# Weight halves stored in one piece each: a two-layer decoder on eight cores

## The chip, the cores and the metric

The kernel runs on all 8 cores of one Trainium2 chip, each core on its own item of the batch. Four cores make a die (0 to 3, 4 to 7). The metric is the device time in microseconds (us) of the slowest core, as the median of several executions. Every core holds its own copy of all inputs, weights among them, in HBM.

## What is computed

Every core has one sequence `x` of 256 rows and 512 columns and a context of the same shape. Six blocks follow each other, each as `x = x + block(layernorm(x))`:

```
x = x + L0_attn(layernorm(x))        # causal attention, 16 heads of 32
x = x + L0_xattn(layernorm(x), ctx)  # softmax over features, no weights
x = x + L0_ffn(layernorm(x))         # gated MLP, 2048 wide, fp8
x = x + L1_attn(layernorm(x))        # attention without mask
x = x + L1_xattn(layernorm(x), ctx)  # by heads, no weights
x = x + L1_ffn(layernorm(x))         # 8 experts of 352 (2 per row) and a shared one of 704
```

The weights are float32 in HBM. The attention and expert weights are split on the chip into a bfloat16 upper part and a bfloat16 rest; the MLP weights are cast to fp8.

## The kernel before

All matrices lie with 128 rows on the 128 partitions. The weights come in 30 loads (`LOADS`), in the order of their use, and each load fills one of four slots of the tile `stage` (`SLOTS = 4`):

- loads 0 to 3: `attn_w` of the first attention (query, key, value, output), 2048 floats per partition, so 1 MB each;
- loads 4 to 11: `mlp_w`, 3072 floats per partition (`STAGE_W`), 1.5 MB each;
- loads 12 to 15: `attn_w` of the second attention;
- loads 16 to 29: `moe_w`, the experts, 3072 floats per partition.

Each load is fetched as two halves of its columns, with a DMA and a semaphore (`w_in`) each: 512 KB for a half of an attention load, 768 KB for the others. That makes 60 DMAs of weights, all issued by SyncE (SP) on one queue, in program order, in `load_sync`. A DMA of load n waits until the same half of load n - 4 has been converted. At the start the order is x (two DMAs), the first half of load 0, the query and key bias, the first half of load 1, the second halves of both, load 2, the output bias (one row of 4 KB broadcast to all partitions), the context, load 3, the transposed context `ctx_t`, `gate_w`, and then the loads 4, 5, ...

In HBM the host (`lay_out`) has put one load after the other, and in a load one row per partition. So a half is 128 pieces with a gap after each: pieces of 4 KB at a pitch of 8 KB for `attn_w`, and of 6 KB at 12 KB for `mlp_w` and `moe_w`.

ScalarE (ACT) waits for a half (`wait_landed`) and writes its upper part (`convert_scalar`, L432), or casts it to fp8 (L434). VectorE (DVE, L443) or GpSimd (POOL, L454) then subtracts it to get the rest. Which of them does it, and when, is written out by hand: `PLANS` has for each phase and engine a string of steps, in which `L121` is half 1 of load 12, `T` takes a transposed tile, `P` a projection, `E` and `e` exponentials. The engines work their strings in order, so a conversion whose half has not landed also holds back what comes after it on ACT. The steps of the first phase on ACT begin `T0 T1 L000 L010 P00 ...`. In the MLP phase they begin `L110 T0 T1 L111 f00 L120 f01 q0`. TensorE (PE) waits for converted halves (L758 and L766 project in attention, L1187 is the MLP's gating product, L1563 and L1576 are the experts).

The two lines that the DMA of a half comes from:

```
half = slice(part * w // 2, (part + 1) * w // 2)
sp.dma_start(m.stage[:, n % SLOTS, half], source[:, half]).then_inc(s.w_in[n % SLOTS][part], 16)
```

Of the kernel before, what the change touches and what calls it, by code (L numbers as in the profile page):

```python
# [15 lines left out]
P = 128  # L16
# [32 lines left out]
STAGE_W = 2 * TILE_W  # L49
SLOTS = 4  # L50
MLP_LOADS = (KC * 2 * HID + HJ * H) // STAGE_W
# [351 lines left out]
def converted(s, n, part):  # L403
    return s.lo[n % SLOTS][part], n // SLOTS + 1


def wait_converted(eng, s, n):
    for part in range(2):
        eng.wait_ge(*converted(s, n, part))
# [47 lines left out]
def load_sync(sp, m, s, dram, out):  # L457

    xr = dram["x"].rearrange("(i p) d -> i p d", p=P)

    def load(n, parts=range(2)):
        name, at, w = LOADS[n]
        source = dram[name][at[0], at[1]] if name == "attn_w" else dram[name][at]
        for part in parts:

            if n >= SLOTS and w == LOADS[n - SLOTS][2]:
                sp.wait_ge(*converted(s, n - SLOTS, part))
            elif n >= SLOTS and part == 0:
                wait_converted(sp, s, n - SLOTS)
            half = slice(part * w // 2, (part + 1) * w // 2)  # L470
            sp.dma_start(m.stage[:, n % SLOTS, half], source[:, half]).then_inc(s.w_in[n % SLOTS][part], 16)

    for i in range(NT):
        sp.dma_start(m.x[:, i, :], xr[i]).then_inc(s.x_in[i], 16)
    load(0, [0])
    sp.dma_start(m.bias_qkv[:, :, :], dram["attn_bqkv"]).then_inc(s.bias_qkv_in, 16)
    load(1, [0])
    for n in range(2):
        load(n, [1])
    load(2)  # L480
    sp.dma_start(m.bias_o[:, :, :], dram["attn_bo"].partition_broadcast(P)).then_inc(s.bias_o_in, 16)
    sp.dma_start(m.context[:, :, :], dram["ctx"].rearrange("(i p) d -> p i d", p=P)).then_inc(s.context_in, 16)
    load(3)
    sp.dma_start(m.ct[:, :, :], dram["ctx_t"]).then_inc(s.context_t_in, 16)
    sp.dma_start(m.gate_w[:, :, :], dram["gate_w"]).then_inc(s.gate_w_in, 16)
    for n in range(4, MOE0 + 2):
        load(n)

    sp.wait_ge(s.sel_ready, 1)
    for part in (1, 2):  # L490
        sp.dma_start(m.selreg[part * E:(part + 1) * E, :], m.selreg[0:E, :]).then_inc(s.sel_copied, 16)
    for n in range(MOE0 + 2, len(LOADS)):
        load(n)
    outr = out.rearrange("(i p) d -> i p d", p=P)
    for i in range(NT):
        sp.wait_ge(s.x_done, NT * 5 + i + 1)
        sp.dma_start(outr[i], m.x[:, i, :]).then_inc(s.out_done, 16)
    sp.wait_ge(s.out_done, 16 * NT)
# [1270 lines left out]
def lay_out(inputs):  # L1769

    a = {k: np.asarray(v) for k, v in inputs.items()}

    def rows(w):
        return w.reshape(w.shape[0] // P, P, w.shape[1]).transpose(1, 0, 2)

    def column_halves(w):
        return w.reshape(P, KC, 2, H // 2).transpose(0, 2, 1, 3)

    def kinds(w):
        four = [rows(w[:, k * H:(k + 1) * H]) for k in range(4)]  # L1780
        return np.stack([(column_halves(x) if k < 2 else x).reshape(P, KC * H) for k, x in enumerate(four)])

    def by_kind(w):
        return w.reshape(w.shape[0], H // HD, 3, HD).transpose(0, 2, 1, 3).reshape(w.shape[0], 3 * H)

    b0 = by_kind(a["L0_attn_b_qkv"][None])[0]
    b1 = np.concatenate([a["L1_attn_bq"], a["L1_attn_bk"], a["L1_attn_bv"]])
    w0 = np.concatenate([by_kind(a["L0_attn_w_qkv"]), a["L0_attn_w_out"]], 1)
    w1 = np.concatenate([a["L1_attn_Wq"].T, a["L1_attn_Wk"].T, a["L1_attn_Wv"].T, a["L1_attn_Wo"].T], 1)
    gating = rows(np.concatenate([a["L0_ffn_w_gating"][0], a["L0_ffn_w_gating"][1]], 1)).reshape(P, KC * 2 * HID)  # L1790
    mlp = np.concatenate([gating, rows(a["L0_ffn_w_linear"]).reshape(P, HJ * H)], 1)

    def hidden_rows(shared, routed):

        return np.concatenate([np.pad(shared, ((0, SHARED_TILES * P - shared.shape[0]), (0, 0))), routed.reshape(-1, H)])

    up1 = hidden_rows(a["L1_ffn_sw1"], a["L1_ffn_w1"])
    up2 = hidden_rows(a["L1_ffn_sw2"], a["L1_ffn_w2"])
    down = hidden_rows(a["L1_ffn_sw3"].T, a["L1_ffn_w3"].transpose(0, 2, 1))
    tiles = []  # L1800
    for t in range(TILES):
        at = slice(t * P, (t + 1) * P)
        tiles.append(np.concatenate([rows(up1[at].T).reshape(P, KC * P), rows(up2[at].T).reshape(P, KC * P), down[at]], 1))
    moe = np.stack([np.concatenate(tiles[2 * g:2 * g + 2], 1) for g in range(GROUPS)])
    weights = {
        "attn_w": np.stack([kinds(w0), kinds(w1)]),
        "attn_bqkv": np.stack([b.reshape(3 * KC, P).T for b in (b0, b1)], 1),
        "attn_bo": np.stack([a["L0_attn_b_out"], a["L1_attn_bo"]]),
        "mlp_w": mlp.reshape(P, MLP_LOADS, STAGE_W).transpose(1, 0, 2),
        "gate_w": rows(a["L1_ffn_gate_w"].T),  # L1810
        "moe_w": moe,
    }
    weights = {k: np.ascontiguousarray(v) for k, v in weights.items()}
    cores = []
    for b in range(NCORES):
        context = a["ctx_2048"][b]
        own = {"x": a["x"][b], "ctx": context, "ctx_t": rows(context.T)}
        cores.append({**{k: np.ascontiguousarray(v) for k, v in own.items()}, **weights})
    return cores
# [14 lines left out]
```

## Time and profile before

| what | us |
|---|---|
| median of 3 runs | 372.64 |
| lowest and highest | 370.9 and 372.67 |
| the profiled execution, its time | 372.28 |
| its span on the slowest core (core 5), first to last instruction | 370.6 |
| spans of all cores | 364.2 to 370.6 |
| PE busy | 304.8 (82%) |
| DVE busy | 223.7 (60%) |
| ACT busy | 185.1 (50%) |
| POOL busy | 89.8 (24%) |
| moved by DMA on a core | 46.22 MB |

The time lies 1.7 us above the span of the slowest core, for what is around the first and the last instruction. Busy times are sums over phases with different limits. Nearly all that DMA moves is weights. A chain of work that goes through a DMA is one where an engine had nothing to do until a transfer had landed.

### The profile page before, as it was taken

How to read it: one execution, taken by the hardware profiler on the slowest of the kernel's cores; microseconds unless marked ns; L12 is line 12 of the kernel's file. 1: busy time of each engine (PE TensorE's matmuls, PEld its weight loads, DVE VectorE, ACT ScalarE, POOL GpSimd, SP SyncE). 2: the span in 40 equal slices, each digit the busy share in tenths (PEclk: the TensorE clock that was granted, in tenths of full speed). 3: DMA queues.
4: the chain of work that ended last, by engine and by line, in shares of the span. 5: the costliest groups of instructions: out<-in, count | busy, mean ns of one | idle time of the engine just before them, and what ended most of it. 6: DMA issues, size and time to landing. Idle time of an engine off the chain costs nothing.

```text
span 370.6 us, 7450 instructions; the slowest of 8 cores (364.2 to 370.6 us)
## 1 busy us (share of the span) xinstructions
PE 304.8 (82%) x3084; PEld 202.6 (55%) x3084; DVE 223.7 (60%) x397; ACT 185.1 (50%) x282; POOL 89.8 (24%) x70
## 2 busy tenths in 40 slices
PE   3586978796877496868868867979999999999996
PEld 2364444543762284435433433458967767876783
DVE  4337557755488536195877687764348497663663
ACT  2447676746587432625433652542544827535330
POOL 4054950101200642580013354000000000026400
PEclk9799899999896989996995995999999999999999
DMA  7969799206940036517000005602003635800001
GB/s 137 335 229 289 226 280 296 70 20 175 270 180 2 0 104 198 223 59 283 3 2 0 2 2 174 254 2 87 3 0 116 226 115 228 312 30 1 2 2 57
DMA packets 10130, 46.22 MB, mean 125 GB/s; under 512 B 1376, under 2 KB 1376, under 8 KB 10096
## 3 DMA queue, kind: packets, MB, share of 16 engines
q1 hardware_dynamic: 10096, 45.74, 38.0%
q8 instruction: 25, 0.41, 0.5%
q14 instruction: 9, 0.07, 0.1%
HBM read 45.12 MB, written 0.52 MB: 123 GB/s over the span
## 4 chain that ended last, share of the span: by engine, by line
PE 60%; DVE 20%; ACT 8%; DMA 6%; issue 4%; SPq 1%; POOL 0%; DVEq 0%; ACTq 0%
PE bank L1563 20%; PE bank L1576 10%; PE bank L758 6%; DMA sb_stage<-attn_w 6%; PE bank L1334 3%; PE bank L1378 3%; PE bank L766 3%; PE bank L1199 3%; PE bank L784 2%; DVE sb_work L990 2%; DVE sb_rowmax L966 2%; ACT sb_freg L434 1%; PE bank L1358 1%; ACT sb_work L1404 1%; PE bank L850 1%
## 5 line engine op out<-in xcount | busy, mean ns | idle before, releaser
L454 POOL TENSOR_TENSOR sb_wreg<-sb_stage,sb_wreg 128x1024 bf16<-128x1024 f32 (+1 forms) x19 | 45.1, 2383 | 155.8 <-ACT sb_wreg L432 155.1
L1563 PE MATMUL bank<-sb_yhi_reg,sb_freg 128*128 128x256 bf16 x256 | 44.9, 273 | 0.7 <-DVE sb_ylo_reg L1636 0.7
L432 ACT CAST sb_wreg<-sb_stage 128x1024 bf16<-128x1024 f32 (+1 forms) x28 | 33.9, 1232 | 13.0 <-DMA sb_stage<-attn_w 6.6
L1563 PE MATMUL bank<-sb_ylo_reg,sb_freg 128*128 128x256 bf16 x128 | 34.9, 273 | 0.0
L1563 PE MATMUL bank<-sb_yhi_reg,sb_wreg 128*128 128x256 bf16 x192 | 33.8, 273 | 0.0
L758 PE MATMUL bank<-sb_yhi_reg,sb_wreg 128*128 128x256 bf16 x128 | 27.5, 309 | 7.6 <-DVE sb_wreg L443 3.0
L575 POOL TENSOR_TENSOR sb_rstd<-sb_var,sb_neghalf 128x1 f32<-128x1 f32 x12 | 8.2, 679 | 87.7 <-DVE sb_var L563 87.7
L1563 PEld LDWEIGHTS bank<-sb_yhi_reg,sb_freg 128*128 128x128 bf16 x256 | 25.0, 98 | 4.3 <-DVE sb_ylo_reg L1636 0.9
L1431 DVE TENSOR_REDUCE sb_rowmax<-bank 128x1 f32<-128x512 f32 x32 | 20.6, 686 | 10.8 <-PE bank L1334 10.3
L1563 PE MATMUL bank<-sb_ylo_reg,sb_wreg 128*128 128x256 bf16 x96 | 26.2, 273 | 0.0
L434 ACT ACTIVATE sb_freg<-sb_stage 128x1536 fp8e4<-128x1536 f32 x16 | 22.9, 1481 | 2.0 <-DMA sb_stage<-mlp_w 2.0
L432 ACT CAST sb_freg<-sb_stage 128x1536 bf16<-128x1536 f32 x16 | 23.1, 1470 | 0.2 <-PE bank L1576 0.2
L443 DVE TENSOR_TENSOR sb_freg<-sb_stage,sb_freg 128x1536 bf16<-128x1536 f32 x10 | 17.5, 1755 | 8.6 <-ACT sb_freg L432 8.6
L1618 ACT CAST sb_work<-sb_work 128x256 bf16<-128x256 f32 x28 | 11.1, 404 | 23.1 <-DVE sb_work L1692 20.0
L597 PE MATMUL bank<-sb_ident 128*128 128x128 bf16 x300 | 20.0, 227 | 2.9 <-DVE sb_bn L559 2.9
L1612 ACT ACTIVATE sb_work<-bank 128x256 f32<-128x256 f32 x28 | 10.6, 382 | 23.5 <-PE bank L1563 23.5
L913 ACT ACTIVATE sb_work<-bank 128x384 f32<-128x384 f32 (+1 forms) x32 | 15.8, 548 | 12.5 <-PE bank L832 12.5
L454 POOL TENSOR_TENSOR sb_freg<-sb_stage,sb_freg 128x1536 bf16<-128x1536 f32 x6 | 18.7, 3128 | 12.9 <-ACT sb_freg L432 12.9
L1576 PE MATMUL bank<-sb_freg,sb_work 128*128 128x512 bf16 x96 | 21.7, 379 | 0.0
L597 PEld LDWEIGHTS bank<-sb_ident 128*128 128x128 bf16 x300 | 18.8, 102 | 4.9 <-DVE sb_bn L559 3.4
L758 PEld LDWEIGHTS bank<-sb_yhi_reg,sb_wreg 128*128 128x128 bf16 x128 | 14.1, 110 | 12.9 <-issue 7.8
L1563 PEld LDWEIGHTS bank<-sb_yhi_reg,sb_wreg 128*128 128x128 bf16 x192 | 18.8, 98 | 3.0
(185 smaller groups left out, 675.8 us busy)
## 6 DMA issues: line engine op xcount, KB each, us to landing
sb_stage<-moe_w SPq DMA_DIRECT2D x28, 768.0 KB, 6.4
sb_stage<-mlp_w SPq DMA_DIRECT2D x16, 768.0 KB, 8.6
sb_stage<-attn_w SPq DMA_DIRECT2D x16, 512.0 KB, 12.4
sb_x<-x SPq DMA_DIRECT2D x2, 256.0 KB, 2.8
sb_bias_o<-attn_bo SPq DMA_DIRECT2D x1, 512.0 KB, 14.4
sb_context<-ctx SPq DMA_DIRECT2D x1, 512.0 KB, 15.2
sb_ct<-ctx_t SPq DMA_DIRECT2D x1, 512.0 KB, 17.2
out<-sb_x SPq DMA_DIRECT2D x2, 256.0 KB, 2.1
```

The lines of the kernel that those rows point to most:

```text
L432: nc.scalar.copy(there[0], whole).then_inc(s.hi[n], 1)
L434: nc.scalar.activation(there[0], whole, ACT.Copy, saturate=False).then_inc(s.lo[n % SLOTS][part], 1)
L443: nc.vector.tensor_tensor(there[1], whole, there[0], ALU.subtract).then_inc(s.lo[n % SLOTS][part], 1)
L454: nc.gpsimd.tensor_tensor(there[1], whole, there[0], ALU.subtract).then_inc(s.lo[n % SLOTS][part], 1)
L597: nc.tensor.matmul(bank[:, 0:P], m.ident16[:, :], m.ident16[:, :], start=True, stop=True)
L758: ins = nc.tensor.matmul(bank[:, 0:S], stat, mov, start=(c == 0 and n == 0), stop=(c == KC - 1 and n == 2))
L766: ins = nc.tensor.matmul(bank[:, :], stat, mov, start=(c == 0 and n == 0), stop=(c == KC - 1 and n == 2))
L913: nc.scalar.activation(a.prob[:, g % 2, r, 0:a.width], a.Y[r][:, 0:a.width], ACT.Exp, scale=a.scale)\
L1199: ins = nc.tensor.matmul(f.O[i][:, :], f.activation(p)[:, k * S + i * P:k * S + (i + 1) * P], m.w_down[:, j, :], start=(j == 0), stop=(j = ...
L1431: nc.vector.tensor_reduce(m.rowmax[:, part % 2, at % 8:at % 8 + 1], h.A[at % 3][:, :], AX.X, ALU.max)\
L1563: ins = nc.tensor.matmul(bank[t % 2][:, 0:S], w[which][:, c, :], y[:, c, :], start=(c == 0 and k == 0), stop=(c == KC - 1 and k == 2))
L1576: ins = nc.tensor.matmul(x.O[i][:, :], hid[t % 4][:, rows], w3[w], start=(t == 0 and k == 0), stop=(t == TILES - 1 and k == 2))
```

## The change

The host stores the two halves of each load one behind the other, so that a half of 512 or 768 KB is one piece of HBM without gaps. The DMA reads it as `source[part]`. Destinations, sizes, semaphores, waits and the order of all instructions stay.

```
-            sp.dma_start(m.stage[:, n % SLOTS, half], source[:, half]).then_inc(s.w_in[n % SLOTS][part], 16)
+            sp.dma_start(m.stage[:, n % SLOTS, half], source[part]).then_inc(s.w_in[n % SLOTS][part], 16)
...
+    def by_half(w):
+        return np.moveaxis(w.reshape(*w.shape[:-1], 2, w.shape[-1] // 2), -2, -3)
+
     weights = {
-        "attn_w": np.stack([kinds(w0), kinds(w1)]),
+        "attn_w": by_half(np.stack([kinds(w0), kinds(w1)])),
...
-        "mlp_w": mlp.reshape(P, MLP_LOADS, STAGE_W).transpose(1, 0, 2),
+        "mlp_w": by_half(mlp.reshape(P, MLP_LOADS, STAGE_W).transpose(1, 0, 2)),
         "gate_w": rows(a["L1_ffn_gate_w"].T),
-        "moe_w": moe,
+        "moe_w": by_half(moe),
     }
```

## Rows read from the trace of the kernel before

**Rows 1.** Spans and mean granted TensorE clock of all cores.

```profile
core 0: 364.2 us, clock 0.934
core 1: 366.3 us, clock 0.939
core 2: 365.5 us, clock 0.939
core 3: 368.4 us, clock 0.935
core 4: 366.4 us, clock 0.935
core 5: 370.6 us, clock 0.926
core 6: 368.9 us, clock 0.935
core 7: 364.2 us, clock 0.939
```

**Rows 2.** The chain that ended last on core 5, shares by engine and line.

```profile
PE 60%; DVE 20%; ACT 8%; DMA 6%; issue 4%; SPq 1%; POOL 0%; DVEq 0%; ACTq 0%
PE bank L1563 20%; PE bank L1576 10%; PE bank L758 6%; DMA sb_stage<-attn_w 6%; PE bank L1334 3%; PE bank L1378 3%; PE bank L766 3%; PE bank L1199 3%; PE bank L784 2%; DVE sb_work L990 2%; DVE sb_rowmax L966 2%; ACT sb_freg L434 1%; PE bank L1358 1%; ACT sb_work L1404 1%; PE bank L850 1%
```

**Rows 3.** The same chain in order of time: start, length, what (us).

```profile
1.71 8.34 DMA sb_stage<-attn_w
...
88.68 12.35 DMA sb_stage<-attn_w
101.06 1.05 ACT sb_wreg L432
```

**Rows 4.** Waits of core 5 for DMAs of weights: us in total, times, longest.

```profile
ACT sb_wreg L432 <- DMA sb_stage<-attn_w: 6.6, 5, 1.7
ACT sb_freg L434 <- DMA sb_stage<-mlp_w: 2.0, 1, 2.0
```

**Rows 5.** Timeline of ACT at the start, core 5: the first two conversions.

```profile
10.07 1.05 ACT L432 CAST sb_wreg<-sb_stage 128x1024 bf16<-128x1024 f32 x1 [1.19 <-DMA sb_stage<-attn_w]
12.56 1.05 ACT L432 CAST sb_wreg<-sb_stage 128x1024 bf16<-128x1024 f32 x1 [1.45 <-DMA sb_stage<-attn_w]
```

**Rows 6.** The same waits on core 0, then core 6 (two rows), then core 7.

```profile
ACT sb_wreg L432 <- DMA sb_stage<-attn_w: 0.3, 1, 0.3
...
ACT sb_wreg L432 <- DMA sb_stage<-attn_w: 4.3, 4, 1.5
ACT sb_freg L434 <- DMA sb_stage<-mlp_w: 0.9, 1, 0.9
...
ACT sb_wreg L432 <- DMA sb_stage<-attn_w: 6.2, 3, 2.9
```

**Rows 7.** DMA view of the whole span, core 5: packets, and issues with us to landing.

```profile
DMA packets 10130, 46.22 MB, mean 125 GB/s; under 512 B 1376, under 2 KB 1376, under 8 KB 10096
sb_stage<-moe_w SPq DMA_DIRECT2D x28, 768.0 KB, 6.4
sb_stage<-attn_w SPq DMA_DIRECT2D x16, 512.0 KB, 12.4
```

**Rows 8.** Stretches of core 5: busy times, PE clock, DMA share, GB/s (last two columns).

```profile
4.00:7.00 3.00, 0.76 (x4) 0.71 (x4) 2.42 (x8) 0.00 (x0) 1.63 (x11) 1.00 0.70 102
7.00:10.00 3.00, 2.53 (x18) 2.07 (x16) 1.47 (x3) 1.17 (x2) 0.00 (x0) 1.00 0.94 170
92.00:96.00 4.00, 3.72 (x21) 2.78 (x22) 0.28 (x1) 1.99 (x3) 0.00 (x0) 0.58 0.87 141
96.00:100.00 4.00, 4.00 (x40) 3.59 (x38) 1.89 (x4) 2.80 (x4) 1.74 (x1) 1.00 1.00 346
100.00:104.00 4.00, 2.19 (x21) 1.76 (x19) 2.99 (x5) 2.94 (x5) 0.39 (x1) 1.00 1.00 355
168.00:172.00 4.00, 2.55 (x43) 1.80 (x45) 1.25 (x3) 1.45 (x3) 0.00 (x0) 0.50 1.01 422
```

**Rows 9.** DMA issues between 255 and 260 us, core 5: one transfer alone.

```profile
sb_stage<-moe_w SPq DMA_DIRECT2D x1, 768.0 KB, 4.2
```

## The prediction

> **What bounds the kernel now.** I read the views in this order: the cores, the chain that ended last, the waits for DMAs, and then the DMA view and its rates in short stretches.
>
> The cores [rows 1] show spans from 364.2 to 370.6 us for the same program, so 6.4 us between the fastest and the slowest core, and the slowest one (core 5) makes the time. The chain [rows 2] is 60% PE, 20% DVE, 8% ACT and only 6% DMA. So the kernel is mostly bound by its arithmetic in the order written out, and a change that touches DMAs alone can work on 6% of the span at most. In order of time these 6% are two pieces [rows 3]: 8.34 us at the start, from the issue of the first half of load 0 to its landing, and 12.35 us from 88.68, when a half of the second attention's weights is awaited. Together 20.7 us.
>
> A landing on the chain is not a stall of its full length, as the engines work meanwhile. What stalls is in the waits: on core 5 ACT idles 6.6 us for `attn_w` in five waits and 2.0 us for `mlp_w` in one [rows 4], so 8.6 us. The first two are 1.19 and 1.45 us, at 8.9 and 11.1 us of the span [rows 5]. For `moe_w`, which is 28 of the 60 weight DMAs [rows 7], no engine of core 5 waits at all: the rows of the waits name only `attn_w` and `mlp_w`. The last third of the span is experts on PE (L1563 and L1576 are 30% of the chain) [rows 2], and their weights come early.
>
> The other cores wait differently: 0.3 us on core 0, 4.3 + 0.9 us on core 6, 6.2 us on core 7 [rows 6]. Core 0 is the fastest and core 6 the second slowest, but core 7 with 6.2 us is as fast as core 0 [rows 1, 6]. So these waits explain a good part of the spread, not all of it.
>
> **The change part by part.** It removes no instruction and adds none. The 60 DMAs of weights keep destination, size, semaphore, wait and place in the queue. Only the addresses that they read differ.
>
> *Number of packets.* The queue's packets can be counted out. 44 halves of 128 rows of 6 KB and 16 halves of 128 rows of 4 KB are 7680. The two DMAs each of x and out and the one of the context have 256 rows of 2 KB each, so 768; `ctx_t` and the output bias have 128 of 4 KB each, and the two copies of the selector have 16: 7680 + 768 + 256 + 16 = 8720. With the 1376 under 512 B this makes 10096, the count below 8 KB [rows 7]. So x, out and `ctx_t`, whose HBM side is already in one piece, go as one packet per partition as well: the row of the destination sets the packet, not the gap in the source. After the change I expect the same 10096. Issue cost: 0.
>
> *Rate of a packet.* This is the one quantity that can change. The best stretch, 168 to 172 us, moves `moe_w` at a pitch of 12 KB with 422 GB/s at a DMA share of 1.01 [rows 8]: all 16 engines without a gap, 26.1 GB/s each. That is the old layout with its gaps. At a share of 1.00 in the stretches from 96 and 100 us it is 346 and 355 GB/s for `attn_w`, so a packet takes 422 / 350 = 1.2 times as long; from 92 to 96 only 141 GB/s at 0.87, and at the start 102 at 0.70 and 170 at 0.94 [rows 8]. The engines are occupied and slow, which means they wait for memory. Is it the gaps? Against it speaks that the same gaps give 422 elsewhere. What the slow stretches have in common is that transfers begin after a pause there, or that all cores load the same things together. The spread between the cores in their waits, for one and the same layout, says the same [rows 4, 6]. I take 0 for the change of a packet's time.
>
> The Trainium skill (HBM Reference, Specifications) says that the two cores of a domain share its bandwidth, about 358 GB/s for each when both stream. The 346 and 355 GB/s from 96 to 104 us agree with it, and by this rule the layout gives nothing there: the sum stays 0.
>
> *Bound of a gain.* If every wait for weights went away and each us of it came off its core, core 5 would end 8.6 us earlier, at 362.0, and core 6 5.2 us earlier, at 363.7. But core 0 waits only 0.3 us, and ends at 363.9 then [rows 1, 4, 6]. So the time can't fall by more than 370.6 - 363.9 = 6.7 us, to 365.6 from the profiled execution's 372.28. A real gain would be a part of this, for a landing that a transfer alone in the queue needs is 4.2 us [rows 9], of which 786 KB at 422 GB/s explain 1.9 us, and the other 2.3 us have nothing to do with the layout of the rows.
>
> *Bound of a loss.* The two landings on the chain have no cover left: ACT already waits at both [rows 3, 4]. If every packet took 1.2 times as long, which is the ratio of the two kinds of stretch above, they would land 0.2 x 20.7 = 4.1 us later, and the time would be 376.4. In the expert phase it would cost nothing. A half alone lands in 4.2 us [rows 9] and no engine waits for `moe_w`, so 20% there (0.8 us a half) are hidden; if that cover went, it would be 0.8 us each time. I keep -6.7 and +4.1 us as ends.
>
> *Sum.* 0 for the issues, 0 for the packets, 0 for the expert phase: 372.28 us, against 372.64 for the median and 370.9 to 372.67 for the runs. I predict 372.3. My best guess leans a little neither way.
>
> **The rivals.**
>
> 1. *Halves in one piece are read faster (below the bound).* For it: occupied and slow engines exactly where the chain hangs on DMAs [rows 3, 8], and there it is mostly `attn_w` with a pitch of 8 KB, of which the first half of a load touches only every second block of 4 KB. If the memory is spread over its channels in such blocks, 16 engines in step would crowd on half of them. Against: 355 GB/s of just this layout, close to the share of each of two cores. If it holds, I take a third of the waits: 8.6 / 3 = 2.9 us on core 5, and core 6 with 368.9 - 1.7 = 367.2 does not overtake it (367.7). The time: 369.4. At most 365.6.
>
> The Trainium skill (DMA: Bandwidth & Descriptors, Latency and other measured facts) has a rule in this direction: large power-of-two pitches between the rows of partitions slow a copy down, and it advises padding or laying tiles out contiguously. Its pitches begin at 512 KiB, those here are 8 and 12 KB, so it would give 0 here; no stretch shown separates pitch from load.
>
> 2. *Halves in one piece are read slower.* The place is the same two landings. In one piece, neighbouring partitions are 4 or 6 KB apart instead of 8 or 12, so the 16 engines in step stand on half the stretch of memory, and the second half of a load no longer lies beside the first one, just read. Price: 20.7 us x the lengthening of a packet. With 10% it is +2.1 us, so 374.4, and with 20% 376.4. It decides (over 0.5%, that is 1.9 us) from 9% on. Against: `ctx_t` and x come in one piece already, and nothing in the rows sets them apart.
>
> 3. *The transfers change, but the end does not feel it.* A first landing 1.2 us earlier gives ACT its conversion earlier [rows 5], and then the transposed x is the later one: 1.19 us is all that can come of the first wait. And core 7 has 6.2 us of waits and is the fastest [rows 1, 6]. Then some tenths of a us: 371.8 to 372.3, no change that can be measured.
>
> 4. *The descriptors are cut in another way,* since a source without gaps can be folded to one long row. Fewer and larger pieces would show as fewer packets. The count above speaks against it. Where it goes I can't say: 1.5 us either way.
>
> **How the numbers follow.** What a measurement of this kernel can tell from no change is about 0.5%, 1.9 us, so 370.8 to 374.5 counts as the same. No change in the packets (the forecast) 0.47, rival 3 0.14, rival 1 0.21, rival 2 0.14, rival 4 0.04. Rival 1 falls under faster with 0.18 and under the same with 0.03, rival 2 under slower with 0.11 and the same with 0.03; rival 4 and the scatter of the forecast's own cases add 0.04 and 0.04 to the two sides, less from the middle. Faster 0.22, the same 0.63, slower 0.15. The range for 8 in 10 is 369.0 to 375.0: it takes in rival 1 with a third of the waits and rival 2 up to 12%. The forecast and rival 3 alone have 370.8 to 373.5.
>
> **What the changed kernel's profile would show.** Right: 10096 packets below 8 KB; the best stretch of `moe_w` again at about 422 GB/s and share 1.0; `attn_w` landing in about 12.4 us in the median; a landing on the chain at the start of about 8.3 us; ACT waiting some us for `attn_w` on some cores and hardly on others. Rival 1: waits for `attn_w` under 3 us on all cores and over 380 GB/s in the stretch behind 90 us. Rival 2: a first landing over 9.2 us, and waits of more than 10 us on the slowest core. Rival 3: shorter landings with the same spans. The prediction is wrong if the rate of a packet depends on the gaps after all: it rests on one reading, that the same layout reaches 422 GB/s in one stretch.

## The result, and the profile after

The changed kernel takes 370.12 us (median of 22 runs) against 372.6 us for the kernel before in the same series. The ratio is 0.9949, with a 95% interval of 0.9928 to 0.997: 1.9 us faster, 0.5%, just where a measurement of this kernel begins to tell a change. The interval leaves no change out. The forecast was 372.3 us and no change, with a range of 369.0 to 375.0: the range holds the time, the direction came from rival 1.

In some executions, and in most of those of the last four kernels below, two or more cores ran at a lower clock; wherever whole times are compared here, only undisturbed dies and runs count, so the ratio above is not that of the two medians, and of e8's seven runs (388.6 to 390.2 us) none counts.

The profiled execution took 368.51 us. The cores view of the kernel after:

```profile
core 0: 363.9 us, clock 0.934
core 1: 365.1 us, clock 0.935
core 2: 366.0 us, clock 0.939
core 3: 365.5 us, clock 0.939
core 4: 366.3 us, clock 0.939
core 5: 363.0 us, clock 0.939
core 6: 364.1 us, clock 0.934
core 7: 366.8 us, clock 0.930
```

Beside [rows 1], the slowest span has come down from 370.6 to 366.8 us, and the mean of the eight from 366.8 to 365.1. These are one execution each, and they are not the same cores: core 5 fell from 370.6 to 363.0, and core 7 rose from 364.2 to 366.8 and is now the slowest. Its page, packets, queue and shares of the chain:

```profile
DMA packets 10130, 46.22 MB, mean 126 GB/s; under 512 B 1376, under 2 KB 1376, under 8 KB 10096
q1 hardware_dynamic: 10096, 45.74, 38.1%
...
PE 61%; DVE 21%; ACT 8%; DMA 4%; issue 4%; POOL 0%; SPq 0%; DVEq 0%; ACTq 0%
...
sb_stage<-moe_w SPq DMA_DIRECT2D x28, 768.0 KB, 6.2
sb_stage<-mlp_w SPq DMA_DIRECT2D x16, 768.0 KB, 8.8
sb_stage<-attn_w SPq DMA_DIRECT2D x16, 512.0 KB, 11.6
```

The packets are the same 10096 as in [rows 7]: the form of the transfers did not change, and `moe_w` lands about as before (6.2 us in the median for 6.4). DMA's share of the chain fell from 6 to 4%. What is left of it, in order of time (start, length, what):

```profile
0.81 3.36 DMA sb_x<-x
...
84.90 11.79 DMA sb_stage<-attn_w
```

The piece of 8.34 us in [rows 3], the landing of the first weights, has left the chain, and x stands in its place. The piece in the MLP phase is still there, 11.79 for 12.35 us. So the chain points to the start. The waits for DMAs of core 7, then its first conversions on ACT:

```profile
DVE sb_bn L559 <- DMA sb_x<-x: 4.2, 1, 4.2
ACT sb_freg L434 <- DMA sb_stage<-mlp_w: 1.7, 2, 1.5
ACT sb_wreg L432 <- DMA sb_stage<-attn_w: 1.1, 1, 1.1
```

```profile
9.43 1.99 ACT L432 CAST sb_wreg<-sb_stage 128x1024 bf16<-128x1024 f32 x2
```

Core 7 waited 6.2 us for `attn_w` before [rows 6]; now 1.1 us (and its span is longer all the same, so that a core's waits alone do not tell when it ends), and its first two conversions follow each other without a gap, where [rows 5] shows 1.19 and 1.45 us ahead of them on core 5. Added up over `attn_w` and `mlp_w` and averaged over the cores, ACT waited 4.4 us before and waits 1.2 us now.

The rate at the start tells why the waits are shorter. Core 2 from 4 to 9 us, before and after (the last two columns are DMA share and GB/s):

```profile
4.00:9.00 5.00, 1.91 (x9) 1.66 (x10) 3.13 (x9) 0.58 (x1) 1.63 (x11) 1.00 0.86 126
```

```profile
4.00:9.00 5.00, 2.52 (x15) 2.27 (x16) 3.43 (x9) 1.05 (x2) 1.63 (x11) 1.00 0.88 242
```

The DMA engines are occupied as much, 0.86 and 0.88, and move 1.9 times as much. Over all cores the mean is 131 GB/s before and 238 after. In the packet records of the traces (mean over 128 packets and eight cores) a packet of load 0's first half took 473 ns and takes 266, one of load 1's first half 303 and now 214, while a packet of 6 KB (`mlp_w`, `moe_w`) took 295 and takes 293. The last packet of the first half was written at 9.0 us and is now at 7.2 us.

Late in the program the rates are not higher: from 158 to 162 us core 5 of the kernel after moves 402 GB/s at a share of 1.00, where [rows 8] has 422 at 1.01.

```profile
158.00:162.00 4.00, 2.48 (x22) 1.49 (x22) 2.96 (x5) 2.67 (x6) 0.00 (x0) 0.70 1.00 402
```

### The profile page after: what moved, and what is told of

It reads as the page before. It is cut to its first block, busy times and chain, and to the rows that moved or that the text cites. A ratio compares the mean times of both kernels' runs of the same rounds, so it can differ in the third digit from the quotient of the medians.

```text
span 366.8 us, 7450 instructions; the slowest of 8 cores (363.0 to 366.8 us)
## 1 busy us (share of the span) xinstructions
PE 303.2 (83%) x3084; PEld 202.3 (55%) x3084; DVE 222.8 (61%) x397; ACT 184.8 (50%) x282; POOL 90.7 (25%) x70
## 2 busy tenths in 40 slices
DMA packets 10130, 46.22 MB, mean 126 GB/s; under 512 B 1376, under 2 KB 1376, under 8 KB 10096
## 3 DMA queue, kind: packets, MB, share of 16 engines
q1 hardware_dynamic: 10096, 45.74, 38.1%
## 4 chain that ended last, share of the span: by engine, by line
PE 61%; DVE 21%; ACT 8%; DMA 4%; issue 4%; POOL 0%; SPq 0%; DVEq 0%; ACTq 0%
PE bank L1563 20%; PE bank L1576 10%; PE bank L758 5%; PE bank L1334 4%; DMA sb_stage<-attn_w 3%; PE bank L1378 3%; PE bank L766 3%; PE bank L1199 2%; PE bank L784 2%; DVE sb_work L990 2%; DVE sb_bn L559 2%; PE bank L597 2%; PE bank L1358 2%; ACT sb_freg L434 1%; DVE sb_rowmax L966 1%
## 5 line engine op out<-in xcount | busy, mean ns | idle before, releaser
L454 POOL TENSOR_TENSOR sb_wreg<-sb_stage,sb_wreg 128x1024 bf16<-128x1024 f32 (+1 forms) x19 | 46.1, 2432 | 153.5 <-ACT sb_wreg L432 152.9
L1563 PE MATMUL bank<-sb_yhi_reg,sb_wreg 128*128 128x256 bf16 x192 | 33.8, 273 | 0.0
L758 PE MATMUL bank<-sb_yhi_reg,sb_wreg 128*128 128x256 bf16 x128 | 23.8, 281 | 6.3 <-DVE sb_wreg L443 1.7
L597 PE MATMUL bank<-sb_ident 128*128 128x128 bf16 x300 | 21.1, 233 | 2.9 <-DVE sb_bn L559 2.9
L1618 ACT CAST sb_work<-sb_work 128x256 bf16<-128x256 f32 x28 | 11.1, 404 | 23.1 <-DVE sb_work L1692 20.0
L597 PEld LDWEIGHTS bank<-sb_ident 128*128 128x128 bf16 x300 | 19.9, 106 | 4.9 <-DVE sb_bn L559 3.4
L1404 ACT ACTIVATE sb_work<-bank 128x512 f32<-128x512 f32 x32 | 16.5, 605 | 8.6 <-PE bank L1363 8.6
L1563 PEld LDWEIGHTS bank<-sb_yhi_reg,sb_wreg 128*128 128x128 bf16 x192 | 18.8, 98 | 3.0
```

What stands on the lines that cost most here:

```text
L454: nc.gpsimd.tensor_tensor(there[1], whole, there[0], ALU.subtract).then_inc(s.lo[n % SLOTS][part], 1)
L597: nc.tensor.matmul(bank[:, 0:P], m.ident16[:, :], m.ident16[:, :], start=True, stop=True)
L758: ins = nc.tensor.matmul(bank[:, 0:S], stat, mov, start=(c == 0 and n == 0), stop=(c == KC - 1 and n == 2))
L1404: nc.scalar.activation(h.prob[:, v % 2, kk, r, :], h.B[r][:, :], ACT.Exp, scale=h.scale).then_inc(s.h_exp, 1)
L1563: ins = nc.tensor.matmul(bank[t % 2][:, 0:S], w[which][:, c, :], y[:, c, :], start=(c == 0 and k == 0), stop=(c == KC - 1 and k == 2))
```

## Experiments

Twelve kernels ran. Beyond the edit shown for each, the arithmetic, the order of instructions and the size of the packets are those of the kernel before. The table gives for each: the ns of a packet of load 0's and load 1's first half (packet records), when the last packet of load 0's first half was written (mean of the cores), the GB/s from 4 to 9 us (mean of the cores), and the difference of the mean core span, over the dies of all timed runs that count, to the kernel before in the same series, with its standard error. The last is finer than the time of the slowest core.

| kernel | pitch of loads 0 to 3 | load 0, load 1, ns | written, us | GB/s | span, us | ratio of times |
|---|---|---|---|---|---|---|
| before | 8 KB, halves interleaved | 473, 303 | 9.0 | 131 | 0 | 1 |
| after | 4 KB | 266, 214 | 7.2 | 238 | see text | 0.9949 |
| e1 | 4 KB, rest as before | 296, 225 | 8.0 | 222 | -1.4 +-0.2 | 0.9958 |
| e2 | as before, rest by halves | 522, 340 | 9.3 | 116 | -0.3 +-0.2 | 0.9998 |
| e3 | 12 KB apart | 348, 199 | 7.6 | 229 | -1.9 +-0.2 | 0.9951 |
| e4 | 36 KB apart | 345, 222 | 7.4 | 221 | -1.5 +-0.25 | 0.9967 |
| e5, 8 KB | 8 KB apart | 429, 183 | 8.5 | 171 | +0.3 +-0.3 | 1.0008 |
| e5, 32 KB | 32 KB apart | 254, 191 | 6.5 | 300 | -1.2 +-0.3 | 0.9964 |
| e6 | as before, touched first | 448, 344 | 10.3 | - | +0.8 +-0.2 | 1.0021 |
| e7 | 4 KB, touched first | 232, 234 | 8.6 | - | +0.7 +-0.25 | 1.0016 |
| e8 | 32 KB apart, other order | 254, 188 | 6.4 | 301 | -2.8 +-1.1 | none |
| e9 | 4 KB, other order | 291, 213 | 7.5 | 238 | -1.6 +-0.4 | 0.9943 |
| e10 | as before, other order | 482, 333 | 9.0 | 130 | +1.6 +-0.4 | none |
| e11 | 16 KB apart | 530, 345 | 9.2 | 115 | -0.6 +-0.4 | none |

The kernel after was timed in a series of its own: its mean core span is 365.6 us, against 367.5, 367.6 and 367.85 us for the kernel before in the three series of experiments, so about -2.0 us. Where the table has no ratio, at most one run counts.

### Where is the gain made: e1 and e2

```
# e1: a tensor of its own for loads 0 to 3, by halves
+            piece = dram["attn0_w"][n, part, :, 0:w // 2] if n < MLP0 else source[:, half]
# e2: the changed kernel, but loads 0 to 3 as before
+            piece = dram["attn0_w"][n, :, half] if n < MLP0 else source[part]
```

Expected of e1: 

> Only loads 0 to 3 (the weights of the first attention) are stored by halves; the MLP, the second attention and the experts keep the old layout. Theory START (the gain is made by the first halves that a core reads in the program, while its engines are occupied and slow between 4 and 9 us): the whole gain, ratio to the kernel before 0.993 to 0.998, rate from 4 to 9 us above 200 GB/s on most cores, no core waits over 0.5 us for its first conversion. Rival EVERYWHERE (each transfer that begins after a pause is some tenths of a us shorter, and these add up along the chain): under half of the gain, 0.997 to 1.000.

Expected of e2: 

> The complement: all loads are stored by halves except loads 0 to 3. START: no change, ratio 0.998 to 1.002, and the rate from 4 to 9 us stays at 118 to 173 GB/s as before. EVERYWHERE: most of the gain, 0.994 to 0.998.

Core 2 of e1, then of e2, from 4 to 9 us:

```profile
4.00:9.00 5.00, 2.03 (x11) 1.79 (x12) 3.25 (x9) 0.59 (x1) 1.64 (x11) 1.00 0.97 235
```

```profile
4.00:9.00 5.00, 2.89 (x19) 2.64 (x20) 3.28 (x10) 1.17 (x2) 1.63 (x11) 1.00 0.83 112
```

e1 has the fast start and a ratio of 0.9958 [0.9936, 0.9981], e2 the slow one and 0.9998 [0.9966, 1.0031]. The layout of four of thirty loads makes most of the gain: -1.4 us of span, of about -2.0 for all thirty, against -0.3 us for the other 26. START stands, and EVERYWHERE falls as an account of the time (its mechanism is there, see below, but is worth little). As START wanted, no core of e1 waits for the first half: every first conversion (9.1 to 10.0 us) follows the turned x without a wait for a DMA.

### Is it the gaps: e3, e4, e5 and e11

Loads 0 to 3 in rows of 4 KB at other pitches, each half in an area of its own, all else as before:

```
+    pitch = 3072    # floats: 12 KB; 9216, 2048, 8192, 4096 in the others
+    first = by_half(kinds(w0))
+        "attn0_w": np.pad(first, ((0, 0), (0, 0), (0, 0), (0, pitch - first.shape[-1]))),
```

Expected at 12 KB: 

> Loads 0 to 3 alone are moved into rows of 4 KB at a pitch of 12 KB, each half in an area of its own, so a half lies spread over 1.5 MB (before 1 MB, in the changed kernel 0.5 MB). All other loads as before. Theory SPREAD (the first halves are slow in proportion to the stretch of memory that they lie over, and the gaps count): slower than before in the first 10 us, rate from 4 to 9 us under 130 GB/s, ratio 1.000 to 1.006. Rival BLOCKS (8 KB is a bad pitch because it leaves out every second block of 4 KB; 12 KB takes even and odd ones in turn): as fast as without gaps, over 200 GB/s, ratio 0.993 to 0.998.

Expected at 36 KB: 

> As the run with 12 KB, but at a pitch of 36 KB, so a half lies over 4.5 MB. SPREAD: clearly slower, first conversion 2 us or more later than before, ratio 1.005 to 1.02. BLOCKS: 36 KB is an odd multiple of 4 KB like 12 KB, so as fast as without gaps, ratio 0.993 to 0.998.

Expected at 8 KB, halves apart: 

> Loads 0 to 3 in rows of 4 KB at a pitch of 8 KB as in the kernel before, but each half in an area of its own instead of in the gaps of the other half. Theory PITCH (the first halves are slow because all rows start at multiples of 8 KB and leave every second block of 4 KB out): as slow as before, rate from 4 to 9 us 115 to 145 GB/s, first conversion at about 9.7 us in the mean, and now the second halves of loads 0 and 1 are slow as well. Rival SHARED (slow because the two halves of a load lie in one another's gaps): fast, over 200 GB/s.

Expected at 32 KB: 

> The same with a pitch of 32 KB, so between the two pitches of 12 and 36 KB that were as fast as rows without gaps, and a power of two. PITCH: under 130 GB/s from 4 to 9 us, first conversion 1 us or more later than before, ratio above 1.002. SHARED: over 200 GB/s, ratio 0.993 to 0.998.

Expected at 16 KB: 

> Loads 0 to 3 at a pitch of 16 KB, halves apart, the missing one between 8 KB (429 to 473 ns per packet of the first half) and 32 KB (254). If the packets get faster with the distance of the rows that the 16 engines read together, 300 to 350 ns and 190 to 260 GB/s from 4 to 9 us. If only 8 KB is bad by a clash of its own, about 260 ns and over 210 GB/s. If it is as slow as 8 KB, over 400 ns.

Core 2 from 4 to 9 us, at 12 KB, 36 KB, 8 KB, 32 KB and 16 KB in this order:

```profile
4.00:9.00 5.00, 2.61 (x16) 2.37 (x17) 3.34 (x9) 1.15 (x3) 1.64 (x11) 1.00 0.90 226
```

```profile
4.00:9.00 5.00, 2.06 (x11) 1.81 (x12) 3.28 (x9) 0.59 (x2) 1.63 (x11) 1.00 0.91 211
```

```profile
4.00:9.00 5.00, 1.55 (x7) 1.37 (x8) 2.97 (x8) 0.43 (x1) 1.63 (x11) 1.00 0.89 188
```

```profile
4.00:9.00 5.00, 2.21 (x12) 1.96 (x13) 3.44 (x9) 0.74 (x2) 1.63 (x11) 1.00 0.89 273
```

```profile
4.00:9.00 5.00, 2.34 (x13) 2.09 (x14) 3.52 (x9) 0.87 (x2) 1.65 (x11) 1.00 0.90 118
```

The share is 0.89 to 0.91 in all five, so only the speed of the packets differs. With gaps of 8 and of 32 KB between the rows the start is nearly as fast as with none (229 and 221 GB/s for 238, and 222 in e1), and the times are 0.9951 [0.9917, 0.9984] and 0.9967 [0.9937, 0.9996]. SPREAD falls: a piece without gaps is not what it takes. BLOCKS was right for these two but falls at 32 KB, which also leaves every second block of 4 KB out and has the fastest start of all (300 GB/s, 254 ns), with a ratio of 0.9964 [0.9943, 0.9985] and a span of -1.2 us, no better than the slower starts of e1, e3 and e4. PITCH, taken on to other powers of two, falls there too. At 8 KB with the halves apart the first half stays slow (429 ns) while load 1's becomes fast (183 for 303 ns); so PITCH was right for load 0 and wrong for load 1, and SHARED the other way round. The rate, 171 GB/s, lies between what the two wanted, and the second halves of loads 0 and 1, which PITCH wanted slow, take 220 and 187 ns. Nothing is gained in time, 1.0008 [0.9987, 1.003]. At 16 KB the start is the slowest of all (530 ns, 115 GB/s), the third of the cases named for it.

What is shown is a table and no rule: for the first half of load 0, pitches of 8 and 16 KB cost 430 to 530 ns a packet, 12 and 36 KB about 345, 4 and 32 KB 254 to 296. It isn't the gap, its size, the stretch of memory read, nor powers of two as such. Nor is it the pitch alone: in the kernel before, the second halves of loads 0 and 1 come right behind the first halves, at the same pitch of 8 KB, and take 165 and 206 ns a packet; at 16 KB they take 168 and 175.

The Trainium skill (DMA: Bandwidth & Descriptors, Latency and other measured facts) reports a loss at power-of-two row pitches of 512 KiB and more, and full rate again with the pitch a few KiB off it or with tiles laid out contiguously. These runs show a loss of the same kind at 8 and 16 KB (131 and 115 GB/s for 238), and both remedies work: 12 KB gives 229, contiguous rows 238. That it takes a large pitch, as the prediction read it, is not so here, and 32 KB, a power of two as well, has no loss at all (300 GB/s); here the measurement decides.

### Is it the first touch: e6 and e7

```
+    for n in range(2):
+        sp.dma_start(m.touch[:, 2 * n:2 * n + 2], dram["attn_w"][0, n, :, H:H + 2]).then_inc(s.touched, 16)
     for i in range(NT):
         sp.dma_start(m.x[:, i, :], xr[i]).then_inc(s.x_in[i], 16)
```

Expected of e6: 

> The kernel before, with two small DMAs ahead of everything that read 8 bytes of every row of loads 0 and 1. Theory COLD (the first read of a stretch of memory in an execution is what is slow, and a row of the old layout is touched whole by a half): the first halves then land at full rate, over 200 GB/s from 5 to 10 us, though x comes about 1 us later. PITCH: rate from 5 to 10 us unchanged at 115 to 145 GB/s, and about 1 us is lost, ratio 1.000 to 1.005.

Expected of e7: 

> The changed kernel with the same two small DMAs ahead. COLD: what is left of the slow start goes too, rate from 5 to 10 us over 300 GB/s. PITCH: rate as in the changed kernel, 210 to 280 GB/s, and x about 1 us later, so the ratio to the kernel before goes from 0.995 to 0.996 to 1.000.

Core 2 of e6, then of e7, from 5 to 10 us:

```profile
5.00:10.00 5.00, 1.83 (x9) 1.58 (x10) 3.06 (x9) 0.59 (x1) 1.34 (x2) 1.00 0.89 152
```

```profile
5.00:10.00 5.00, 1.90 (x9) 1.66 (x10) 3.22 (x9) 0.59 (x1) 1.34 (x2) 1.00 1.00 283
```

Over the cores it is 147 GB/s in e6 and 265 in e7, and a packet of the first half of e6 takes 448 ns, as before. COLD falls: rows that were read some us earlier are as slow. e7 tells something more. The layout keeps its fast start, but the touches make x late: its two halves are written at 5.0 and 6.5 us instead of 3.1 and 4.2. The ratio is 1.0016 [0.9989, 1.0043], the same as e6's 1.0021 [0.9999, 1.0043]. So with x late no gain in time from the layout was seen, which fits a gain that exists only as far as the weights, and not x, are last. It is not shown cleanly, as x is not equally late in the two: its second half is written at 5.9 us in e6 and at 6.5 in e7. That cost of x was more than expected: ratios of 0.996 to 1.000 were on record for e7, and its mean span is +0.7 +-0.25 us.

### What is late next: e8, e9 and e10

ACT idles for some 5 us until the first turned tile of x. In these kernels the first half is converted in that gap:

```
-T0 T1 L000 L010 P00 ...     (ACT)         -Y0 Y1 T0 T1 L000 P00 ...     (DVE)
+L000 T0 T1 L010 P00 ...                   +Y0 Y1 L000 T0 T1 P00 ...
```

Expected of e8: 

> Loads 0 to 3 at a pitch of 32 KB, the fastest first landing so far (300 GB/s from 4 to 9 us), all other loads by halves in one piece, and ACT and DVE convert the first half of load 0 ahead of their shares of the turned x (steps L000 T0 T1 L010 on ACT, L000 T0 T1 on DVE) instead of behind them. Theory COVER (with the early landing the first wait is gone, and what is late next is the turned x, behind which the conversion stands; so only an order that uses the idle 5 us of ACT can turn an earlier landing into time): the first projection begins about 1 us earlier than in the changed kernel (10.7 instead of 11.7 us), ratio 0.988 to 0.993. Rival PACE (after the first half the pace is set by the later halves of the queue, and an earlier start only waits there): ratio as the changed kernel, 0.993 to 0.997.

Expected of e9: 

> The changed kernel with the same order of conversions. Its first half lands at 7.2 us in the mean, half a us before ACT takes the first turned tile. COVER: first projection 0.3 to 0.8 us earlier than in the changed kernel, ratio 0.991 to 0.995. PACE: as the changed kernel, 0.993 to 0.997.

Expected of e10: 

> The kernel before with the same order of conversions: its first half lands at 9.0 us, so now the turned x waits behind it. COVER: the first projection comes about 0.7 us later than before, ratio 1.001 to 1.004. PACE: no change, 0.999 to 1.001.

The timeline of ACT on core 2 of e8, and its first matrix product of the projection:

```profile
7.83 1.05 ACT L432 CAST sb_wreg<-sb_stage 128x1024 bf16<-128x1024 f32 x1 [5.75 <-DMA sb_stage<-attn_w]
8.78 1.06 ACT L892 CAST sb_yhi_reg<-bank 128x512 bf16<-128x512 f32 x2
9.99 1.04 ACT L432 CAST sb_wreg<-sb_stage 128x1024 bf16<-128x1024 f32 x1
```

```profile
11.43 0.27 PE L759 MATMUL bank<-sb_yhi_reg,sb_wreg 128*128 128x256 bf16 x1 [1.72 <-DVE sb_ylo_reg L951]
```

In e8 PE waits for the turned x (L951) and no longer for weights. The first projection begins at 11.1 us in the mean of the cores, 11.7 in the changed kernel, 12.2 before: 0.6 us of the 1 expected. The feature phase begins at 70.4 us in both (before: 72.3), which looks like PACE, but rests on one execution of each, in which the cores of e8 lie between 68.2 and 72.5 us. In e9 the half is converted only from 8.1 us on, as a conversion starts some 0.6 us after the last packet is written, and the projection begins at 11.7, nothing gained; the ratio 0.9943 [0.9914, 0.9973], from three runs, is the changed kernel's. In e10 ACT holds the turned x back:

```profile
9.65 1.04 ACT L432 CAST sb_wreg<-sb_stage 128x1024 bf16<-128x1024 f32 x1 [7.57 <-DMA sb_stage<-attn_w]
10.60 1.06 ACT L891 CAST sb_yhi_reg<-bank 128x512 bf16<-128x512 f32 x2
```

The projection begins 1.05 us later than in the kernel before, and the cores end 1.6 +-0.4 us later, at the upper end of what COVER expected and against PACE.

What sets the cores of one execution apart is another thing, which the experiments did not control. In the kernel before, the matmuls of the first projection between 13 and 20 us, on core 0 and then on core 6:

```profile
L758 PE MATMUL bank<-sb_yhi_reg,sb_wreg 128*128 128x256 bf16 x26 | 4.8, 273 | 1.5 <-DVE sb_split L954 1.5
```

```profile
L758 PE MATMUL bank<-sb_yhi_reg,sb_wreg 128*128 128x256 bf16 x19 | 6.3, 417 | 3.9 <-DVE sb_wreg L443 2.8 <-DVE sb_split L954 1.1
```

The clock column says 1.00 for both. But on core 5 from 146.7 us on, where it says 0.50, the same matmuls take 408 ns:

```profile
146.70:150.00 3.30, 3.30 (x18) 2.34 (x16) 0.50 0.93 332
L758 PE MATMUL bank<-sb_yhi_reg,sb_wreg 128*128 128x256 bf16 x11 | 3.5, 408 | 0.6 <-issue 0.6
```

So core 6 ran at the lower of TensorE's two levels (1.2 GHz) and core 0 at the upper one (2.4 GHz). Cores 0 and 7 had no such slow matmul in this projection and are the fastest in [rows 1], though core 7 waited 6.2 us for weights; the other six had 12 to 36 of them. An estimate by least squares over the 112 cores of the 14 profiled executions gives the start of the feature phase with a scatter of 0.4 us from three terms: 1.0 us for each us of the first projection's start, 0.7 for each us that its matmuls took beyond 273 ns each, and 0.4 for each us at a granted clock of 0.50 between 30 and 70 us. The landing of load 1's first half adds 0.04 +-0.03 us for a us.

So being late at the first projection is passed on (e10), and that being early is not, as PACE has it, is not shown: in the one execution of e8 slow matmuls took 2.3 us a core beyond 273 ns each, against 1.8 in the changed kernel, and together with the third term (2.1 us a core for 1.7) this makes up for its earlier start. e8 has the shortest mean span, -2.8 +-1.1 us, but from only three dies. Counted by pairs of cores instead of dies, the spans are 364.5 +-0.4 us in e8 (16 pairs), 365.7 +-0.2 in e9 (29) and 367.3 +-0.2 in the kernel before of the same series (42), which speaks for COVER. Whether e8 beats the changed kernel is not settled.

## Why the prediction was right, and where it was wrong

*What bounds the kernel.* Right in the main: the chain had 6% of DMA to work on, and has 4% in the profile after. That the waits explain a good part of the spread between the cores is not borne out: core 7 now waits 5.1 us less for `attn_w` and ends 2.6 us later, and the puzzle that the prediction names, core 7 as fast as core 0, goes with TensorE's level in the first projection, as above.

*Number of packets and issues, 0.* Right, 10096 again.

*Rate of a packet, 0.* This step failed. It argued from later stretches to the first microseconds: from `moe_w`, which reaches 422 GB/s with gaps, on the ground that it is "the same layout", and from `attn_w` with 355 GB/s behind 96 us. The first isn't the same layout: the pitch is 12 KB there and 8 KB here, and e3, e5 and e11 show that the pitch counts at the start. The second is, but there it costs little. For `mlp_w` and `moe_w` the 0 was right in the mean (295 and 293 ns). For the first half of load 0 the packets went from 473 to 266 ns. The slow stretches 4 to 7 and 7 to 10 us of [rows 8], set down to the start and to all cores loading together, were partly the layout. Partly only: at the best pitch that half still takes 254 ns, while the later halves of `attn_w` in the kernel after take 171 to 214 ns in the mean.

*Where it shows.* The prediction gave both landings the same weight. In time, only the one at the start counted: in the second attention the half on the chain still lands 11.79 us after its issue, and changing it with the MLP and the experts gave -0.3 +-0.2 us. Its packets did move, though. The first half of load 12, the first transfer of the second attention, takes 264 to 368 ns a packet in the nine kernels that have it at 8 KB, and 206 to 234 in the five that have it without gaps (272 before, 206 after). And the first 24 packets of a transfer of 6 KB rows after a pause of 1.5 us or more take 553 to 588 ns in those nine kernels and 448 to 504 in the five (565 before, 448 after), while those after the first 32 are equal (261 and 253). So the layout acts behind pauses all along, but 24 packets on 16 engines make it under 0.2 us a transfer, by an estimate, and in the whole time it is lost in the noise.

*Bound of a gain, 6.7 us.* It held, and its warning was right: core 0 hardly waited and stayed at 363.9 us.

*Rival 1.* Right in direction and near in size: a third of the waits, 2.9 us, against 1.9 measured. ACT's waits fell by 3.2 us in the mean, the spans by 1.7 in the profiled executions and about 2.0 in the timed ones. Its sign in the waits came: no core waits more than 1.2 us for `attn_w`, and under 3 was named. Its reason, every second block of 4 KB, fits 8, 12, 16 and 36 KB and is refuted by 32 KB. Its other sign, over 380 GB/s behind 90 us, did not come (307 GB/s from 92 to 96 us on core 7).

```profile
92.00:96.00 4.00, 4.00 (x39) 3.57 (x37) 1.77 (x3) 3.18 (x4) 2.12 (x1) 1.00 1.00 307
```

*Rival 3.* Its mechanism is real: x took the weights' place on the chain, the first projection moved by only 0.5 us, and with x late (e7) no gain was seen. Its sum, some tenths of a us, was too small. In the profiles the cores are 1.9 us ahead at the feature phase. By the estimate above, 0.5 of these come from the first projection and some 1.2 from TensorE's level in these two executions, and the halves behind the first, which land 1.7 to 2.1 us earlier as well (load 1's first half written at 9.1 instead of 11.0 us, its second at 12.3 instead of 14.4), add little. But the timed runs gain 1.4 to 2.0 us too, in e1, e3, e4 and the kernel after, and where they gain what goes beyond the first projection's 0.5 is open: it may be the halves behind the first, or TensorE's level.

*Rivals 2 and 4.* Neither happened.

*The numbers.* Right in the range, wrong by the one term that was put at nothing, the packet's time. That the range holds the result is in part luck: the effect that the forecast put at nothing is there, and its small size, not the forecast's reason, kept the time in the range.

Open: why 8 and 16 KB are slow and 32 KB is fast, why at 8 KB only the first halves are slow, and why those of the second attention less so (272 ns for 473). That all cores read in step only at the start may be a reason for the last; no run changed that. Nor do the runs separate pitch from the place of a half in memory, which e5 at 8 KB moved as well.

## What to carry to other kernels

Look for stretches where the DMA share is near 1 and the GB/s are low: there the speed of packets is open, and a layout of the weights, which costs nothing on the chip, may double it. Don't argue from one tensor's rate to another's with a different pitch, and try two or three pitches rather than only closing the gaps. And ask before what stands next behind the landing: here x. An effect of half a percent is not to be read from one profiled execution of each kernel: by TensorE's level in the first 20 us alone, cores of the same kernel stood some us apart.

## What the runs showed of the hardware that was not expected

Reads of 4 KB rows at the start of the program ran at 115 GB/s with a row pitch of 16 KB and 300 GB/s with 32 KB, at shares of 0.85 and 0.96 (means of the cores). Reading 8 bytes of each row some us before did not speed the reads up (448 ns a packet for 473). And two small DMAs ahead of x, of 128 pieces of 8 bytes each, made its second half arrive 1.8 to 2.3 us later, at 5.9 and 6.5 us for 4.1 and 4.2. In the first projection the same 128x256 matmuls took 273 ns on some cores and 417 on others, with 1.00 in the clock column for both.
